# Attention terms of the destinations, spread to the edges by two 256-column products per edge group

## The chip, the cores and the metric

The kernel runs on one core of a Trainium2 chip. The metric is the time of one execution on the device in microseconds (us); lower is better. A core has five engines with instruction streams of their own, which meet only at semaphores: TensorE (matrix products, PE in the profile; PEld is its loading of weights), VectorE (DVE), ScalarE (ACT), GpSimd (POOL) and SyncE (SP, which issues DMAs). SBUF is the working memory of 128 partitions, PSUM the memory of 8 banks into which TensorE writes.

## The reference

One layer of a graph network on 3125 nodes of 256 features and 53125 edges (random ones in both directions and a loop at each node), sorted by destination. A graph attention with 4 heads of 64 channels and a linear attention both read the normalised rows; their results are added to x; then a mixture of 8 experts (top 2, 256 to 1024 to 256) is added.

```python
xn = _layernorm(x)
h = (xn @ W).reshape(n, HEADS, C)
a_src = einsum('nhc,hc->nh', h, att_src); a_dst = einsum('nhc,hc->nh', h, att_dst)
logits = a_src[src] + a_dst[dst]                    # per edge and head
logits = where(logits >= 0, logits, 0.2 * logits)
ex = exp(logits - seg_max[dst])
alpha = ex / segment_sum(ex, dst)[dst]
gat = relu(segment_sum(alpha * h[src], dst) + bias)
x = x + gat + linear_attention(xn)
x = x + experts(_layernorm(x))
```

The change is about `a_dst[dst]` and a second term per destination: a bound that takes the place of `seg_max`. Four heads of each make 8 numbers per destination, which have to reach each of its edges.

## The kernel before, in words

**Setup (0 to about 91 us).** Rows are normalised, turned and projected. Each row of `h` with its 4 source terms goes to a table in DRAM (`h_table`). The 8 destination terms of each node stay in SBUF, in `adc`, arranged as windows of 128 nodes that start every 64 nodes.

**Edge stage (about 91 to 590 us).** The edges form 416 tiles of 128, one edge per partition; 4 tiles are an edge group, and the stage is 104 steps of one group each, written out in order (`steps`). Everything of a step is issued in the order of the code on its engine; semaphores that count steps join the engines.

- GpSimd (line 568): per group 4 indirect gathers of 128 rows out of `h_table` into `gathered`, a ring of 8 groups. A group's gathers wait until TensorE has summed the group 8 before (`summed`).
- ScalarE (`off` 653, `hotT` 662): six groups ahead it makes the one-hot matrix of the group turned (nodes of the window on partitions, 512 edges in columns), `one_hotT`, in two operations of 512 columns. `exps` (680) takes the exponentials of the logits of the group two ahead, 16 columns, twice.
- TensorE (`spread` 825): three groups ahead, four products, one per tile: `one_hotT` of the tile is the weight, the 8 columns of the window in `adc` move. The result, edges on partitions and 8 columns per tile, lies in one of four banks (`ad_bank`). `chain` (835) adds small work in the other half of that bank (`spare_of`): in the steps 12, 14, ... 60 the linear attention of one node tile, later turned rows and gate products. Then come the group's own products (887): weights `one_hot`, moving `gathered`, into `sum_bank`.
- VectorE (`step` 1252), for group n in a step: `weigh(n)` (1173) multiplies gathered rows by their weights, 1024 columns; `logits(n + 2, part 0)` (1161) adds the gathered source terms and the spread terms, and waits for gather and spread; `hot` (1136) makes the one-hot matrix of group n + 5, 512 columns, by comparing lane numbers with the edges' places; in 25 steps a mixed tile is added (1267); then `logits` part 1 (1164), the slope; `add_sums(n - 2)` (1148), two additions into `acc`; `logits` part 2 (1168). At set steps node work follows (`scale` 1186, `merge` 1197, statistics) for batches of up to 4 node tiles that are complete.

VectorE's lane numbers for `hot` lie in PSUM: before the loop line 1320 copies `iota_row` into the columns 128 to 255 of each of the four banks (`lanes`).

**Expert stage (about 634 us to the end).** 53 tiles of rows are gathered, multiplied by the experts' weights and added to the result. The stretch between (590 to 634 us) finishes the last nodes and sorts rows by expert.

## Time and profile before

| | us |
|---|---|
| median of 3 runs (lowest, highest) | 1045.78 (1042.72, 1047.23) |
| profiled execution, its own time | 1045.17 |
| its span, first to last instruction | 1043.3 |

| engine | busy us | share of the span |
|---|---|---|
| TensorE products | 889.9 | 85% |
| TensorE weight loads | 794.4 | 76% |
| GpSimd | 553.2 | 53% |
| VectorE | 503.0 | 48% |
| ScalarE | 398.0 | 38% |

Shares of busy time are averages over stages in which different engines set the pace, so they don't say what sets it in one. For that one reads the idle time in front of an engine's instructions and what ended it: "<-issue" means that the engine waited for nothing that the profile shows, "<-DMA" or an engine's name means that this came last. A form with 1024 columns stands as 128x1024 (partitions x elements). Matrix products in 32-bit numbers run as two passes, so 4 products of the code are 8 in the profile.

### The profile page before, as it was taken

The numbers are of one execution on the slowest core, as the hardware profiler recorded it, in microseconds if no ns is written. First come the engines' busy times: TensorE is split into PE (matmuls) and PEld (weight loads), VectorE is DVE, ScalarE is ACT, GpSimd is POOL, SyncE is SP. The second block draws the span as 40 slices with busy tenths as digits, with TensorE's granted clock in tenths as the row PEclk, the third lists the DMA queues.
The fourth block names the chain that finished last, engine by engine and source line by source line (L and its number), as shares of the span: only waits on it lengthen the run. The fifth ranks groups of instructions, "written<-read, shape, count | busy, mean of one in ns | idle before, by whom it ended". The sixth has DMA issues, their size and how long they took to land. (4 is left out here: it accounts for less than half of the span.)

```text
span 1043.3 us, 18625 instructions
## 1 busy us (share of the span) xinstructions
PE 889.9 (85%) x5126; PEld 794.4 (76%) x5127; DVE 503.0 (48%) x1357; ACT 398.0 (38%) x1098; POOL 553.2 (53%) x572
## 2 busy tenths in 40 slices
PE   6996978678887778878778757999999999999994
PEld 5896867567775667767666646999999999999993
DVE  5789866766676676676676582111111111111111
ACT  3665433343353344343343234333333333333330
POOL 2076777777777777777777132333333333333331
PEclk8997987888789887687768658999999999999997
DMA  7344544455455555455454297565665656565651
GB/s 216 104 128 128 148 138 129 136 154 151 138 147 157 137 149 158 129 157 155 129 152 127 73 305 245 154 198 159 195 176 176 175 177 191 162 200 158 194 157 16
DMA packets 76492, 163.67 MB, mean 157 GB/s; under 512 B 11535, under 2 KB 40867, under 8 KB 76305
## 3 DMA queue, kind: packets, MB, share of 16 engines
q0 software_dynamic: 30144, 69.30, 27.8%
q1 hardware_dynamic: 45729, 93.15, 26.1%
q8 instruction: 25, 0.41, 0.2%
q10 hardware_dynamic: 560, 0.52, 0.1%
q14 instruction: 34, 0.28, 0.1%
HBM read 145.95 MB, written 16.99 MB: 156 GB/s over the span
## 5 line engine op out<-in xcount | busy, mean ns | idle before, releaser
L568 POOL DMA_INDIRECT gathered<-h_table,src_row x416 | 397.0, 954 | 132.5 <-issue 126.4
L887 PE MATMUL bank<-gathered,one_hot 128*128 128x260 f32 x832 | 271.0, 483 | 89.0 <-DVE gathered L1173 88.8
L887 PEld LDWEIGHTS bank<-gathered,one_hot 128*128 128x128 f32 x832 | 190.7, 239 | 136.3 <-issue 102.1
L1660 POOL DMA_INDIRECT out<-y,add_index x53 | 84.4, 1593 | 245.4 <-DVE read_index L1750 122.0
L1682 ACT ACTIVATE hiddenT<-bank,b_slot 128x128 f32<-128x128 f32 x424 | 121.1, 369 | 243.9 <-PE bank L1717 243.7
L1717 PEld LDWEIGHTS bank<-xgT,acc 128*128 128x128 f32 x1696 | 198.5, 193 | 2.6
L1717 PE MATMUL bank<-xgT,acc 128*128 128x128 f32 x1696 | 198.6, 276 | 0.0
L1735 PE MATMUL bank<-w_sb,hiddenT 128*128 x848 | 192.8, 381 | 0.0
L1735 PEld LDWEIGHTS bank<-w_sb,hiddenT 128*128 128x128 f32 x848 | 157.0, 190 | 20.6
L831 PEld LDWEIGHTS bank<-adc,w_sb 128*128 128x128 f32 x832 | 127.4, 219 | 18.8 <-issue 8.7
L1769 DVE CAST add_index<-slot_token 128x1 uint32 (+1 forms) x53 | 8.2, 154 | 270.2 <-PE bank L1735 270.2
L682 ACT ACTIVATE bank<-z 128x16 f32<-128x16 f32 x104 | 19.5, 187 | 293.2 <-DVE z L1168 293.2
L1173 DVE TENSOR_TENSOR gathered<-gathered,bank 128x1024 f32<-128x1024 f32 x104 | 126.1, 1213 | 0.1
L831 PE MATMUL bank<-adc,w_sb 128*128 x832 | 113.5, 264 | 8.7 <-DVE w_sb L1340 8.7
L1148 DVE TENSOR_TENSOR acc<-acc,bank 64x260 f32 x208 | 87.8, 422 | 33.0 <-issue 20.3
L660 ACT ACTIVATE w_sb<-w_sb,minus_lane 128x512 f32<-128x512 int16 x104 | 74.8, 719 | 13.3 <-ACT w_sb L665 4.8
L1161 DVE TENSOR_TENSOR z<-gathered,bank 128x16 f32<-128x16 f32 x104 | 17.8, 171 | 122.0 <-DMA gathered<-h_table,src_row 121.4
L665 ACT ACTIVATE w_sb<-w_sb,ones 128x512 f32<-128x512 f32 x104 | 73.6, 708 | 0.4
L1136 DVE TENSOR_TENSOR one_hot<-bank,beyond 128x512 f32<-128x512 f32 x104 | 70.8, 684 | 0.2 <-DVE acc L1325 0.2
L1648 POOL DMA_INDIRECT xg<-xn_table,read_index x53 | 52.2, 984 | 22.2 <-issue 15.8
L856 PE MATMUL bank<-w_mix,xnT 128*128 128x256 f32 x100 | 31.5, 443 | 0.0
L1757 DVE COPY b_slot<-b_cols 128x8 f32 x53 | 9.4, 177 | 43.1 <-issue 36.9
(237 smaller groups left out, 670.6 us busy)
## 6 DMA issues: line engine op xcount, KB each, us to landing
acc<-in_L_ffn_W SPq DMA_DIRECT2D x53, 1024.0 KB, 6.6
w_sb<-key_table SPq DMA_DIRECT2D x52, 256.0 KB, 3.4
w_sb<-in_L_ffn_W SPq DMA_DIRECT2D x8, 1024.0 KB, 12.4
gathered<-h_table,src_row POOLq DMA_INDIRECT x416, 2.9
h_table<-acc SPq DMA_DIRECT2D x25, 130.0 KB, 2.0
out<-w_sb SPq DMA_DIRECT2D x5, 512.0 KB
xn_table<-w_sb SPq DMA_DIRECT2D x5, 512.0 KB, 4.6
xs<-in_x SPq DMA_DIRECT2D x3, 640.0 KB, 10.6
```

What stands on the lines that cost most here:

```text
L568: pool.indirect_dma_start(gathered[:, r, j, :], None, h_table, bass.IndirectOffsetOnAxis(ap=src_row[:, t:t + 1], axis=0)).then_inc(gather_ ...
L660: act.activation(key_offs, keys[:, q % KEYS, s % KBLK, :], ACT.Abs, bias=minus_lane[:, :]).then_inc(key_off, 1)
L665: act.activation(one_hotT[:, r % HOTS, :, :].rearrange("p a b -> p (a b)"), key_offs, ACT.Relu, bias=ones[:, 0:1], scale=-1.0).then_inc(ho ...
L831: mm = pe.matmul(ad_bank[r % ADS][:, j * 2 * HEADS:(j + 1) * 2 * HEADS], one_hotT[:, r % HOTS, j, :], flat(adc[:, bass.ds(k, 1), :]), star ...
L887: mm = pe.matmul(sum_bank[r % SUMS][:, 0:ROW], one_hot[:, r, j, :], gathered[:, r, j, :], start=(j == 0), stop=(j == G - 1))
L1136: dve.tensor_tensor(one_hot[:, r, :, :], lanes(place).unsqueeze(1).broadcast_to((P, G, P)), local[:, bass.ds(s * G, G)].unsqueeze(2).broad ...
L1148: dve.tensor_tensor(total, total, sum_bank[r % SUMS][part_of, 0:ROW], ALU.add).then_inc(added, 1)
L1173: dve.tensor_tensor(message, message, alpha(r).unsqueeze(3).broadcast_to((P, G, HEADS, C)), ALU.mult).then_inc(weighted, 1)
L1660: pool.indirect_dma_start(out, bass.IndirectOffsetOnAxis(ap=add_index[:, k:k + 1], axis=0), y[:, k, :], None, compute_op=ALU.add).then_inc ...
L1682: op = act.activation(hiddenT[:, k, g * P:(g + 1) * P], bank[1 + 2 * k + half][:, f * P:(f + 1) * P], ACT.Gelu, bias=b1_slot[:, k, g:g + 1])
L1717: mm = pe.matmul(bank[1 + 2 * k + f // 4][:, f % 4 * P:(f % 4 + 1) * P], w1_slot[:, k, c, f * P:(f + 1) * P], xgT[:, k, c * P:(c + 1) * P] ...
L1735: mm = pe.matmul(bank[5 + k][:, 0:D], hiddenT[:, k, f * P:(f + 1) * P], flat(w2_sb[:, bass.ds(e * KF + f, 1), :]), start=(f == 0), stop=(f ...
```

## The change

The spread turns round. Its weight is now the window's 8 columns, repeated 8 times to 64 (`ad_wide`, made by ScalarE, `widen_terms`), and `one_hotT` moves, 256 edges at a time: two products per group, one into the partitions 0 to 63 of the bank and one into 64 to 127. The result has the terms on partitions and the edges in columns. Four VectorE transposes in blocks of 32x32 turn it, one for each 32 partitions, from PSUM into SBUF (`ad_edge`, which takes the place of the output bias `b_o` once that has been added to all rows); after it each edge again has its 8 terms in its own partition. Since the spread now fills the columns 0 to 255 of the bank, the lane numbers leave PSUM: `hot` compares with `iota_row` in SBUF. Weights of the edges and the gate products move within the bank, and the step of a gate product is put on the first step without a mixed tile.

```diff
+COPIES = P // 2 // (2 * HEADS)
+QUAD = 32
...
-        gates[s + 1] = k
+        s += 1
+        while s in mixes:
+            s += 1
+        gates[s] = k
...
+            ad_wide = sb(scope, "ad_wide", [P, HOTS, COPIES, 2 * HEADS])
+            ad_edge = b_o.rearrange("p (a c) -> p a c", a=2)
...
+                    def widen_terms(s):
+                        act.sem_inc(waited, 1)
+                        act.load([win_reg], win[0:1, bass.ds(s, 1)])
+                        k = act.snap(win_reg, min_val=0, max_val=NW - 1)
+                        act.activation(ad_wide[:, s % HOTS, :, :], adc[:, bass.ds(k, 1), :].broadcast_to((P, COPIES, 2 * HEADS)),
+                                       ACT.Copy).then_inc(ad_wide_ready, 1)
...
                             act.wait_ge(ad_ready, n + FAR_ON - HOTS + 1)
+                            widen_terms(s + FAR_ON)
                             hotT(n + FAR_ON, r + FAR_ON)
...
-                        pe.load([win_reg], win[0:1, bass.ds(s, 1)])
-                        k = pe.snap(win_reg, min_val=0, max_val=NW - 1)
+                        pe.wait_ge(ad_wide_ready, n + 1)
                         pe.wait_ge(hotT_ready, n + 1 + AHEAD)
-                        for j in range(G):
-                            mm = pe.matmul(ad_bank[r % ADS][:, j * 2 * HEADS:(j + 1) * 2 * HEADS], one_hotT[:, r % HOTS, j, :],
-                                           flat(adc[:, bass.ds(k, 1), :]), start=True, stop=True)
+                        edges = one_hotT[:, r % HOTS, :, :].rearrange("p b (q e) -> p q b e", e=QUAD)
+                        for half in range(2):
+                            low = half * HALF
+                            mm = pe.matmul(ad_bank[r % ADS][low:low + HALF, 0:2 * P], flat(ad_wide[:, r % HOTS, :, :]),
+                                           edges[:, 2 * half:2 * half + 2, :, :], start=True, stop=True)
...
-                        dve.tensor_tensor(one_hot[:, r, :, :], lanes(place).unsqueeze(1).broadcast_to((P, G, P)),
+                        dve.tensor_tensor(one_hot[:, r, :, :], iota_row[:, :].unsqueeze(1).broadcast_to((P, G, P)),
...
-                        ad = ad_bank[r % ADS][:, 0:G * 2 * HEADS].rearrange("p (j a) -> p j a", j=G)
+                        ad = ad_edge[:, r % 2, :].rearrange("p (j c) -> p j c", c=QUAD)
...
+                        if part_no == -1:
+                            dve.wait_ge(ad_ready, n + 1)
+                            for q in range(P // QUAD):
+                                own = slice(q * QUAD, (q + 1) * QUAD)
+                                dve.transpose(ad_edge[own, r % 2, :],
+                                              ad_bank[r % ADS][own, q % 2 * P:(q % 2 + 1) * P]).then_inc(ad_turned, 1)
+                        elif part_no == 0:
                             dve.wait_ge(gather_done[r], ring_count(n, r))
-                            dve.wait_ge(ad_ready, n + 1)
+                            dve.wait_ge(ad_turned, n * 4 + 4)
...
                         weigh(n, r)
-                        if ahead >= 2:
-                            logits(n + 2, (r + 2) % RING, 0)
+                        logits(n + 2, (r + 2) % RING, -1)
                         if ahead >= 5:
-                            hot(s + 5, (r + 5) % RING, r + 2)
+                            hot(s + 5, (r + 5) % RING)
+                        logits(n + 2, (r + 2) % RING, 0)
...
-                            for r in range(ADS):
-                                dve.tensor_copy(lanes(r), iota_row[:, :]).then_inc(lanes_ready, 1)
...
                         for r in range(2):
-                            for part_no in range(3):
+                            dve.wait_ge(residual_ready, NR)
+                            for part_no in range(-1, 3):
                                 logits(c * NGRP + r, r, part_no)
```

How the instructions stand on VectorE in a plain step of the loop, before. In these rows the name `w_sb` covers all that lies in one large SBUF buffer, `ad_edge` and `one_hotT` among it.

```order
L1173 TENSOR_TENSOR gathered<-gathered,bank 128x4x256 [waits exp_ready]
L1161 TENSOR_TENSOR z<-gathered,bank 128x16 [waits ad_ready,gather_done1]
L1136 TENSOR_TENSOR one_hot<-bank,beyond 128x512
L1163 ISA
L1164 SCALAR_TENSOR_TENSOR z<-z 128x16 [waits logit_step]
```

And the same place in the changed kernel.

```order
L1198 TENSOR_TENSOR gathered<-gathered,bank 128x4x256 [waits exp_ready]
L1181 STREAM_TRANSPOSE w_sb<-bank 32x128 [waits ad_ready]
L1181 STREAM_TRANSPOSE w_sb<-bank 32x128 x3
L1155 TENSOR_TENSOR one_hot<-iota_row,beyond 128x512
L1185 ISA [waits gather_done3]
L1186 TENSOR_TENSOR z<-gathered,w_sb 128x16 [waits ad_turned]
L1188 ISA
L1189 SCALAR_TENSOR_TENSOR z<-z 128x16 [waits logit_step]
```

Four transposes stand behind the weighing, and the comparison has moved ahead of the addition and of its wait for the gather; both inputs of comparison and addition lie in SBUF now.

On TensorE, a step of the loop before, from the spread to the wait for the weighed rows (a step with a turned row in `chain`).

```order
L827 TENSOR_LOAD win
L828 ISA
L831 ISA [waits hotT_ready]
L831 MATMUL bank<-adc,w_sb 128x8 x4
L859 REGISTER_ALU
L861 MATMUL bank<-ident,w_sb 128x128 [waits xn2_ready]
L861 MATMUL bank<-ident,w_sb 128x128
L885 ISA [waits weighted]
```

The same in the changed kernel.

```order
L847 REGISTER_ALU [waits ad_wide_ready]
L851 MATMUL bank<-w_sb,ad_wide 64x256 [waits hotT_ready]
L851 MATMUL bank<-w_sb,ad_wide 64x256
L879 REGISTER_ALU
L881 MATMUL bank<-ident,w_sb 128x128 [waits xn2_ready]
L881 MATMUL bank<-ident,w_sb 128x128
L905 ISA [waits weighted]
```

The register load has gone to ScalarE, and four products of 8 columns became two of 256; the rest of the step keeps its order.

## Rows read from the trace of the kernel before

**Rows 1.** Windows: stretch, length, busy us by engine (instructions), granted clock, DMA

```profile
core 0: us, PE busy (x) PEld busy (x) DVE busy (x) ACT busy (x) POOL busy (x), PEclk, DMA share, GB/s
121.00:577.00 456.00, 364.95 (x1670) 310.40 (x1670) 303.46 (x737) 175.27 (x414) 345.42 (x364) 0.81 0.52 143
634.00:1043.00 409.00, 389.32 (x2650) 363.79 (x2650) 63.06 (x264) 137.14 (x478) 136.58 (x106) 0.98 0.57 167
```

**Rows 2.** Page, groups of instructions: busy, mean ns of one, idle before, what ended it

```profile
L568 POOL DMA_INDIRECT gathered<-h_table,src_row x416 | 397.0, 954 | 132.5 <-issue 126.4
L887 PE MATMUL bank<-gathered,one_hot 128*128 128x260 f32 x832 | 271.0, 483 | 89.0 <-DVE gathered L1173 88.8
...
L831 PE MATMUL bank<-adc,w_sb 128*128 x832 | 113.5, 264 | 8.7 <-DVE w_sb L1340 8.7
...
L1161 DVE TENSOR_TENSOR z<-gathered,bank 128x16 f32<-128x16 f32 x104 | 17.8, 171 | 122.0 <-DMA gathered<-h_table,src_row 121.4
```

**Rows 3.** Waits of GpSimd: us in total, times, longest us

```profile
POOL gathered L568 <- issue: 126.4, 408, 2.4
...
POOL gathered L568 <- PE bank L887: 6.1, 8, 4.0
```

**Rows 4.** Timeline of one plain step: start us, duration us, engine, line, idle before

```profile
405.99 0.95 POOL L568 DMA_INDIRECT gathered<-h_table,src_row  x1 [0.30 <-issue]
...
408.77 0.17 DVE L1161 TENSOR_TENSOR z<-gathered,bank 128x16 f32<-128x16 f32 x1 [1.76 <-DMA gathered<-h_table,src_row]
...
408.86 0.68 DVE L1136 TENSOR_TENSOR one_hot<-bank,beyond 128x512 f32<-128x512 f32 x1
...
409.46 0.17 DVE L1164 SCALAR_TENSOR_TENSOR z<-z 128x16 f32<-128x16 f32 x1
...
410.83 1.22 DVE L1173 TENSOR_TENSOR gathered<-gathered,bank 128x1024 f32<-128x1024 f32 x1
...
410.99 0.95 POOL L568 DMA_INDIRECT gathered<-h_table,src_row  x1 [0.30 <-issue]
...
412.24 0.95 POOL L568 DMA_INDIRECT gathered<-h_table,src_row  x1 [0.30 <-issue]
...
413.76 0.17 DVE L1161 TENSOR_TENSOR z<-gathered,bank 128x16 f32<-128x16 f32 x1 [1.71 <-DMA gathered<-h_table,src_row]
```

**Rows 5.** Timeline: gathers begun beside three long VectorE operations

```profile
319.29 0.68 DVE L1136 TENSOR_TENSOR one_hot<-bank,beyond 128x512 f32<-128x512 f32 x1
319.70 0.95 POOL L568 DMA_INDIRECT gathered<-h_table,src_row  x1 [0.30 <-issue]
...
521.33 1.23 DVE L1186 TENSOR_TENSOR w_sb<-acc,w_sb 128x1024 f32<-128x1024 f32 x1
...
522.24 1.14 POOL L568 DMA_INDIRECT gathered<-h_table,src_row  x1 [0.30 <-issue]
...
525.84 1.22 DVE L1197 SCALAR_TENSOR_TENSOR w_sb<-w_sb 128x1024 f32<-128x1024 f32 x1
...
526.18 1.70 POOL L568 DMA_INDIRECT gathered<-h_table,src_row  x1 [0.30 <-issue]
...
526.97 1.22 DVE L1173 TENSOR_TENSOR gathered<-gathered,bank 128x1024 f32<-128x1024 f32 x1
```

**Rows 6.** Timeline of VectorE's setup: the copies of the lane numbers

```profile
71.19 0.86 DVE L1320 COPY bank<-iota_row 128x128 f32<-128x128 f32 x4
71.96 1.47 DVE L1325 TENSOR_TENSOR acc<-acc,bank 128x1280 f32<-128x1280 f32 x1
```

**Rows 7.** Groups of instructions, 120 to 650 us: the mixed tiles

```profile
L1267 DVE TENSOR_TENSOR w_sb<-xs,bank 128x256 f32<-128x256 f32 x25 | 10.3, 411 | 0.0
```

**Rows 8.** The gathers by line: ns min/median/max, first and last start us

```profile
L568 POOL DMA_INDIRECT gathered<-h_table,src_row x416: 941/946/1696, 51.2 to 577.3; - x139
```

**Rows 9.** Groups of instructions, 51 to 97 us: the first gathers

```profile
L568 POOL DMA_INDIRECT gathered<-h_table,src_row x33 | 33.0, 999 | 15.8 <-issue 11.8 <-PE bank L887 4.0
```

**Rows 10.** Timeline of the stage's end on VectorE

```profile
582.26 0.17 DVE L1161 TENSOR_TENSOR z<-gathered,bank 128x16 f32<-128x16 f32 x1
...
584.19 0.88 DVE L1148 TENSOR_TENSOR acc<-acc,bank 64x260 f32 x2 [0.69 <-PE bank L887]
```

More of the change, by code:

```diff
@@ L346, in gates_at @@
             def gates_at(r):
-                return ad_bank[r % ADS][:, 32:32 + G * NX].rearrange("p (t e) -> p t e", e=NX)
+                return ad_bank[r % ADS][:, 256:256 + G * NX].rearrange("p (t e) -> p t e", e=NX)
             def mixed_tile(s):
@@ L354, in alpha @@
             def alpha(r):
-                return ad_bank[r % ADS][:, 64:64 + G * HEADS].rearrange("p (j h) -> p j h", j=G)
+                return ad_bank[r % ADS][:, 0:G * HEADS].rearrange("p (j h) -> p j h", j=G)
             self_alpha = bank[7][:, 384:384 + NT * HEADS].rearrange("p (t h) -> p t h", t=NT)
@@ L393, in graph_layer @@
             ad_ready = sem("ad_ready")
+            ad_wide_ready = sem("ad_wide_ready")
+            ad_turned = sem("ad_turned")
             logit_step = sem("logit_step")
@@ L660, in off @@
                         act.activation(key_offs, keys[:, q % KEYS, s % KBLK, :], ACT.Abs, bias=minus_lane[:, :]).then_inc(key_off, 1)
+                    win_reg = act.alloc_register("act_win")
+                    def widen_terms(s):
[4 more added lines that the diff above has]
+                                       ACT.Copy).then_inc(ad_wide_ready, 1)
                     def hotT(n, r):
@@ L709, in _ @@
                     with act.Fori(0, passes) as c:
+                        act.wait_ge(windows_ready, c * 2 + 2)
+                        act.sem_inc(waited, 1)
+                        act.wait_ge(pool_ready, 3)
                         for r in range(FAR_ON):
@@ L713, in _ @@
                                 act.wait_ge(ad_ready, c * NGRP + r - HOTS + 1)
+                            widen_terms(r)
                             hotT(c * NGRP + r, r)
@@ L893, in _ @@
                     pe.wait_ge(pool_ready, 3)
-                    pe.wait_ge(lanes_ready, ADS)
                     with pe.Fori(0, passes) as c:
@@ L1132, in _, with hot @@
                     half_regs = [dve.alloc_register(f"dve_half{j}") for j in range(2)]
-                    def hot(s, r, place):
-                        dve.tensor_tensor(one_hot[:, r, :, :], lanes(place).unsqueeze(1).broadcast_to((P, G, P)),
+                    def hot(s, r):
+                        dve.tensor_tensor(one_hot[:, r, :, :], iota_row[:, :].unsqueeze(1).broadcast_to((P, G, P)),
                                           local[:, bass.ds(s * G, G)].unsqueeze(2).broadcast_to((P, G, P)),
@@ L1238, in last_steps @@
                         add_sums(n - 1, s - 1, r - 1)
+                        logits(n + 2, r + 2, -1)
                         logits(n + 2, r + 2, 0)
@@ L1326, in _ @@
                                                   ALU.mult).then_inc(self_ready, 1)
-                        dve.wait_ge(lanes_ready, ADS)
                         dve.wait_ge(self_ready, NR)
@@ L1330, in _ @@
                         for r in range(5):
-                            hot(r, r, 3)
+                            hot(r, r)
                         with dve.If(c == 0):
```

5 lines of the change are left out of this document (removed).

## The prediction

> **What bounds the kernel now.** I read the page first for where the time lies, then the waits of the engines in the stretch that the change touches, then single steps in order of time. The last 409 us are the expert stage; there TensorE is busy 389 us at a granted clock of 0.98 [rows 1]. The change doesn't touch that stage, so it moves as a block. The edge stage before it, 104 steps of one edge group each, is where the edit is, and there no engine of the page looks full: in its 456 us from 121 to 577 TensorE has 365 busy, VectorE 303, GpSimd 345, ScalarE 175 [rows 1]. The waits tell more. VectorE's term addition (L1161) waited 121 us, nearly all of it for gathered rows [rows 2], and TensorE's group products (L887) 89 us, nearly all of it for VectorE [rows 2]. GpSimd, which issues the gathers, waited 126 us on "issue" and only 6.1 us on TensorE, 4.0 of it at one time [rows 3]. "Issue" here is 0.30 us before each of 416 gathers of 954 ns [rows 2, 4]; GpSimd issues one gather after another at a pitch of 1.25 us, 4 x 1.25 = 5.0 us per group, and never stops. The chain is: gather issue, landing, VectorE, TensorE, and only the first link is full. So whatever the change saves on TensorE is worth nothing in itself, and what it adds costs only where it makes a gather start or end later, or where it stands ahead of the first gathers that wait or behind the last one.
>
> **One step in order of time.** Call T the moment at which VectorE's addition for the group two ahead begins, 408.77 in [rows 4]. The last gather of that group began at T - 2.78. The following ones start at T + 2.22 (410.99) and T + 3.47 (412.24), and by the pitch at T - 0.28, T + 0.97 and T + 4.72. VectorE goes on with the one-hot comparison (0.68), the slope, the two sums and the subtraction, and begins weighing at T + 2.06 [rows 4]. An operation of the same 1024 columns holds the engine for 1.13 before the next begins (L1197 to L1173 [rows 5]), so VectorE is idle from about T + 3.2 to the next T, 4.99 after this one.
>
> **The change part by part.** *TensorE.* Eight passes of 8 columns (264 ns mean, L831) go per group and four of 256 columns come, which I price as L887's of 260 columns (483 ns mean) [rows 2]: 2.1 us become 1.9. TensorE is idle for 456 - 365 = 91 us of the stretch [rows 1], so neither sign reaches the gathers: 0. Without that cover the edit would be worth 104 x 0.2 = 21 us at most.
>
> *ScalarE.* One register load and one copy of 64 columns a step: the two 16-column ones and the two 512-column ones of a step don't fill it (175 of 456 us [rows 1]), and terms are widened three steps before TensorE asks: 0.
>
> *VectorE, transposes.* Four per group, each 32 partitions by 128 columns out of PSUM. The trace has none. Start to start an operation takes between 0.09 us (16 columns, L1161 to L1136 [rows 4]) and 0.60 us (512 columns, L1136 to L1164 [rows 4]). The nearest row is the four 128-column copies of L1320, which go in this change: 71.19 to 71.96, 0.19 us each [rows 6]. I take p = 0.19, so 0.77 us per group, and keep both ends. *The limit:* without the comparison between them the slope begins 0.2 after the addition and not 0.69, so weighing begins at T + 1.57, the transposes at T + 2.70 and the comparison, now behind them, at T + 2.70 + 4p; with its 0.60 a plain step fills 3.3 + 4p. Mixed tiles (25 of 0.41, of which 0.08 overlap [rows 7]) and node work (ten of 1.2, and in smaller pieces about as much again, some 28 us) add 0.4 per step on average. 3.7 + 4p reaches 5.0 at p = 0.32. Below that VectorE's idle time hides the transposes; above it VectorE becomes the bound.
>
> *VectorE, the comparison's first operand.* This edit I weigh most. L1136 read its lane numbers from a PSUM bank; now they come from iota_row in SBUF, like its second operand. The trace shows what gathers do beside both kinds. Beside the present comparison a gather that began 0.41 us into it took 0.95 [rows 5]. Beside an operation with both operands in SBUF a gather doesn't get on: L1197 ran from 525.84 to 527.06, the gather begun at 526.18 took 1.70 and ended at 527.88, 0.82 after it. L1186 ended at 522.56, the gather begun at 522.24 took 1.14 and ended at 523.38, again 0.82 after it [rows 5]. A normal gather takes 0.946 [rows 8]. So a gather is held when the point 0.13 us behind its start falls into such an operation, until the operation ends. For a comparison of 0.68 that is a window of 0.55 us against a gather pitch of 1.25. With the phase taken as spread out, a comparison hits a gather with chance 0.44 and costs half of 0.55: 0.55 x 0.55 / (2 x 1.25) = 0.121 us. 99 comparisons run in the loop: 12.0 us, all of it on the full link.
>
> The Trainium skill (SBUF — State Buffer, "Who interferes with whom") says that a VectorE instruction with two SBUF inputs contends with a GpSimd instruction that reads SBUF, and infers that descriptor generation is spared, since it needs the write side. By that inference the 12 us would be nothing. The two gathers above disagree with the inference and agree with the first half (1.70 and 1.14 against 0.946), so I keep the 12.
>
> *The phase.* At p = 0.19 the comparison of a plain step starts at T + 3.46 and a gather at T + 3.47: a full hit of 0.54. The hit delays the next gathers, so in the following step that gather lies half a microsecond later and mostly clears; a plain run would hit every second time. At p = 0.23 or more the gather is past its point and a plain step is free; a mixed step, 0.33 later, is free in both cases. Late landings and node work shift T against the gathers all along. That is why I take the spread-out value, between none and one in two. The Trainium skill (VectorE: DVE Perf Modes, "The three transpose paths") gives 311 ns for a VectorE transpose of 128x128 in bf16; no run here shows one yet. By it p would be near 0.22, at the edge of the free side, and the sum would lean toward rival B.
>
> *Node work.* L1186 and L1197, about 1.23 us each, ten long ones, already hold gathers: the mean of 954 against the median of 946 over 416 gathers [rows 2, 8] is 3.3 us, of which the 33 gathers up to 97 us have 33 x (999 - 946) = 1.7 [rows 9]. As these operations start about half a microsecond earlier in their step, their hits are drawn anew: window 1.10, 1.10 x 1.10 / 2.5 = 0.48 each, 4.8 in place of 1.6: +3.2, between -1.6 and 11 - 1.6 = +9.4.
>
> *Ahead of the loop.* VectorE's setup ends in the first weighing, and gather 33 waited 4.0 us for the first products [rows 9]. There the copies of L1320 go (-0.77 [rows 6]), two groups' transposes come (8 x 0.19 = 1.54) and two waits for the last of them (0.1 each): +1.0. The setup's own comparisons hold a few early gathers, which these 4.0 hide.
>
> *Behind it.* The last gather began at 577.3 [rows 8] and by T - 2.78 had landed near 580.1, but its addition began only at 582.26: VectorE was late [rows 10]. The last transposes (0.77) lie in that chain; the sums behind waited 0.69 for TensorE [rows 10], which covers part. I take +0.4, between 0 and 0.77.
>
> *Sum.* 12.0 + 3.2 + 1.0 + 0.4 = +16.6. The profiled execution took 1045.17 (span 1043.3, 1.9 around it): 1061.8. The median of the runs shown, 1045.78, lies 0.6 above that execution, well inside the uncertainty of the terms; I forecast 1062.
>
> **The rivals.**
> B, no hits, not slower: the comparison falls between two gathers in nearly every step, because p is 0.23 or more and each landing sets the phase anew; the point is p against 0.23. For it: VectorE's wait for a gather ties its phase to the gathers in most steps. Against it: landings scatter and mixed steps differ by 0.33. What is left is 1.0 + 0.4: 1047.
> C, a hit every second step: p near 0.19 and the phase locked on it: 50 x 0.55 = 27 in place of 12, 15 more than the forecast: 1077. For it: the arithmetic of plain steps; against it: the 25 mixed steps.
> D, VectorE becomes the bound: p above 0.32. At the upper end of 0.60, 99 x (3.7 + 2.4 - 5.0) = 110: 1155; at 0.40 some 30: 1076. Against it: 128-column rows lie near 0.19.
> E, faster: nothing on GpSimd's issue shrinks, and the one wait that could (4.0) stands behind VectorE's setup, which grows.
>
> **How the numbers follow.** Forecast (A) 0.58, B 0.17, C 0.15, D 0.07, E 0.03. A alone covers 1053 to 1070. The range leaves out E, half of B, and D's upper part: 1047 to 1082. Under 0.5% (5.2 us), about what a measurement of this kernel can tell from no change, lie most of B and a little of A: same 0.18; slower 0.79; faster 0.03.
>
> **What would show it.** In the changed profile the gathers' mean rises from 954 to about 990 ns with their median still at 946, and those above 0.97 end 0.82 after a comparison from iota_row; GpSimd still waits on "issue"; the last gather begins near 593 in place of 577; a transpose's start to start is about 0.2; the expert stage keeps its 409 us. I am wrong if gathers beside the new comparison still take 0.95 (B), if GpSimd starts to wait for TensorE's products while VectorE has no idle left (D), or if the expert stage moves.

## The result: slower by 8%, and VectorE sets the pace

The changed kernel takes 1130.9 us (median of 8 runs, 1129.7 to 1134.6), the kernel before 1044.7 beside it (8 runs, 1042.7 to 1049.6): a ratio of 1.0825, with a 95% interval of 1.0803 to 1.0848. The forecast was 1062, with a range up to 1082. So the direction was right and the size wrong: the measured loss is 86 us where 16.6 were worked out. Of the experiments' runs, one of e7 (1114.9 us) lies 2% above the fastest of its kernel; it counts as a slow run, and the figures of e7 leave it out.

Where the time went, from the profiled executions (spans 1043.3 and 1128.1 us; the weighing of L1173 is L1198 now):

| stretch | before | after | difference |
|---|---|---|---|
| start to the first weighing | 91.05 | 94.42 | +3.4 |
| first to last weighing (103 steps) | 494.05 | 573.82 | +79.8 |
| last weighing to the end | 458.2 | 459.9 | +1.7 |

Nearly all of it is in the edge stage. The windows of that stage and of the expert stage come first, to be held against [rows 1]: length, busy us (and instructions) of PE, PEld, DVE, ACT and POOL, granted clock, DMA share, GB/s.

```profile
121.00:660.00 539.00, 367.09 (x1364) 230.53 (x1362) 449.20 (x1152) 204.36 (x527) 365.89 (x368) 0.83 0.45 124
720.00:1128.00 408.00, 392.13 (x2650) 365.52 (x2650) 62.77 (x261) 136.84 (x478) 134.62 (x104) 0.98 0.57 165
```

The expert stage is what it was: 392 us of TensorE work in 408 us at a granted clock of 0.98. In the edge stage VectorE went from 303 busy us in 456 (67%) to 449 in 539 (83%). The groups of instructions on the page answer to [rows 2]: busy us and mean ns of one, then the idle time ahead and what ended most of it.

```profile
L573 POOL DMA_INDIRECT gathered<-h_table,src_row x416 | 413.4, 994 | 173.3 <-issue 119.0
L907 PE MATMUL bank<-gathered,one_hot 128*128 128x260 f32 x832 | 279.5, 494 | 171.1 <-DVE gathered L1198 170.6
...
L1181 DVE STREAM_TRANSPOSE w_sb<-bank 32x128 f32<-32x128 f32 x416 | 130.0, 313 | 9.8
L1167 DVE TENSOR_TENSOR acc<-acc,bank 64x260 f32 x208 | 88.0, 423 | 73.8 <-issue 60.8
...
L851 PE MATMUL bank<-w_sb,ad_wide 128*64 128x256 f32 x416 | 78.4, 462 | 9.4 <-DVE w_sb L1363 9.4
```

Three things are to be read here. The gathers' mean rose to 994 ns; the forecast said about 990. The transposes are busy 130.0 us. And the two sums into `acc` (L1167) stand behind 60.8 us of "issue", a wait that the prediction took for a constant of the step. The row of the term addition, from the groups of VectorE's instructions, has lost its wait for gathers:

```profile
L1186 DVE TENSOR_TENSOR z<-gathered,w_sb 128x16 f32<-128x16 f32 x104 | 17.8, 171 | 0.2
```

It waited 121.4 us for gathers before [rows 2] and 0.2 us in all now. The waits of GpSimd turned the other way, against [rows 3] (us in total, times, longest):

```profile
POOL gathered L573 <- issue: 119.0, 379, 2.3
POOL gathered L573 <- PE bank L907: 54.3, 37, 7.4
```

GpSimd waits 54.3 us for TensorE's products, which wait for VectorE. That is the sign that the prediction gave for its rival D: VectorE has no idle time left, and gathers, the full link before, are now ahead of their use and stopped by the ring of 8 groups. The last gather begins 58 us later than before (635.3 against 577.3), the last weighing 83 us later.

One plain step in order of time shows what fills it, to be held against [rows 4]. A start here may lie before the end of the row above it: neighbouring operations overlap a little.

```profile
470.01 1.22 DVE L1198 TENSOR_TENSOR gathered<-gathered,bank 128x1024 f32<-128x1024 f32 x1
471.15 1.34 DVE L1181 STREAM_TRANSPOSE w_sb<-bank 32x128 f32<-32x128 f32 x4
...
472.53 0.69 DVE L1155 TENSOR_TENSOR one_hot<-iota_row,beyond 128x512 f32<-128x512 f32 x1
...
472.79 1.25 POOL L573 DMA_INDIRECT gathered<-h_table,src_row  x1 [0.30 <-issue]
...
473.14 0.17 DVE L1186 TENSOR_TENSOR z<-gathered,w_sb 128x16 f32<-128x16 f32 x1
473.34 0.17 DVE L1189 SCALAR_TENSOR_TENSOR z<-z 128x16 f32<-128x16 f32 x1
...
474.20 0.88 DVE L1167 TENSOR_TENSOR acc<-acc,bank 64x260 f32 x2 [0.69 <-issue]
475.11 0.17 DVE L1193 TENSOR_TENSOR z<-z,w_sb 128x16 f32<-128x16 f32 x1
475.31 1.22 DVE L1198 TENSOR_TENSOR gathered<-gathered,bank 128x1024 f32<-128x1024 f32 x1
```

From weighing to weighing 5.30 us pass, and 0.69 of them, ahead of the sums, are VectorE's only idle time. Start to start: weighing 1.14, four transposes 1.38 (0.345 each), comparison 0.61, addition 0.20, slope with the wait behind it 0.86, sums 0.91, subtraction 0.20. Of the 78 steps that begin between 121 and 560 us the median is 5.31 and the mean 5.61, above the 5.0 in which GpSimd makes a group.

What VectorE needed for a step before is seen only where gathered rows lay ready, just behind the setup:

```profile
98.91 1.22 DVE L1173 TENSOR_TENSOR gathered<-gathered,bank 128x1024 f32<-128x1024 f32 x1
100.04 0.17 DVE L1161 TENSOR_TENSOR z<-gathered,bank 128x16 f32<-128x16 f32 x1
100.12 0.68 DVE L1136 TENSOR_TENSOR one_hot<-bank,beyond 128x512 f32<-128x512 f32 x1
100.72 0.17 DVE L1164 SCALAR_TENSOR_TENSOR z<-z 128x16 f32<-128x16 f32 x1
101.10 0.88 DVE L1148 TENSOR_TENSOR acc<-acc,bank 64x260 f32 x2 [0.22 <-issue]
102.01 0.17 DVE L1168 TENSOR_TENSOR z<-z,bank 128x16 f32<-128x16 f32 x1
102.10 1.22 DVE L1173 TENSOR_TENSOR gathered<-gathered,bank 128x1024 f32<-128x1024 f32 x1
```

3.19 us. So the change added 2.11 us to VectorE's plain step, and the prediction had 0.77 for the transposes. Compared operation by operation: transposes 1.38; the wait and slope ahead of the sums 0.86 in place of 0.38, which is 0.48; the addition, beside which the comparison used to run, 0.12; the weighing, which used to begin 0.09 behind the subtraction and now begins 0.20 behind it, 0.11. Together 2.09.

### The profile page after: what moved, and what is told of

It is laid out like the page before. It is cut to its first block and busy times, and to the rows that moved or that the text cites. A ratio compares the mean times of both kernels' runs of the same rounds, so it can differ in the third digit from the quotient of the medians.

```text
span 1128.1 us, 18321 instructions
## 1 busy us (share of the span) xinstructions
PE 883.7 (78%) x4710; PEld 699.2 (62%) x4711; DVE 647.3 (57%) x1769; ACT 420.6 (37%) x1202; POOL 569.6 (50%) x572
## 5 line engine op out<-in xcount | busy, mean ns | idle before, releaser
L573 POOL DMA_INDIRECT gathered<-h_table,src_row x416 | 413.4, 994 | 173.3 <-issue 119.0
L907 PE MATMUL bank<-gathered,one_hot 128*128 128x260 f32 x832 | 279.5, 494 | 171.1 <-DVE gathered L1198 170.6
L907 PEld LDWEIGHTS bank<-gathered,one_hot 128*128 128x128 f32 x832 | 193.4, 243 | 245.1 <-issue 208.5
L1181 DVE STREAM_TRANSPOSE w_sb<-bank 32x128 f32<-32x128 f32 x416 | 130.0, 313 | 9.8
L1167 DVE TENSOR_TENSOR acc<-acc,bank 64x260 f32 x208 | 88.0, 423 | 73.8 <-issue 60.8
L1198 DVE TENSOR_TENSOR gathered<-gathered,bank 128x1024 f32<-128x1024 f32 x104 | 127.0, 1222 | 3.2
L851 PE MATMUL bank<-w_sb,ad_wide 128*64 128x256 f32 x416 | 78.4, 462 | 9.4 <-DVE w_sb L1363 9.4
L1155 DVE TENSOR_TENSOR one_hot<-iota_row,beyond 128x512 f32<-128x512 f32 x104 | 71.8, 693 | 3.6 <-DVE acc L1349 0.5
L851 PEld LDWEIGHTS bank<-w_sb,ad_wide 128*64 128x64 f32 x416 | 23.7, 155 | 55.0 <-issue 53.2
L1781 DVE COPY b_slot<-b_cols 128x8 f32 x53 | 9.7, 183 | 46.9 <-issue 39.8
L674 ACT ACTIVATE ad_wide<-adc 128x64 f32 x104 | 26.4, 254 | 13.3 <-issue 13.3
```

Of the source, the lines that this page charges most:

```text
L573: pool.indirect_dma_start(gathered[:, r, j, :], None, h_table, bass.IndirectOffsetOnAxis(ap=src_row[:, t:t + 1], axis=0)).then_inc(gather_ ...
L851: mm = pe.matmul(ad_bank[r % ADS][low:low + HALF, 0:2 * P], flat(ad_wide[:, r % HOTS, :, :]), edges[:, 2 * half:2 * half + 2, :, :], start ...
L907: mm = pe.matmul(sum_bank[r % SUMS][:, 0:ROW], one_hot[:, r, j, :], gathered[:, r, j, :], start=(j == 0), stop=(j == G - 1))
L1167: dve.tensor_tensor(total, total, sum_bank[r % SUMS][part_of, 0:ROW], ALU.add).then_inc(added, 1)
L1181: dve.transpose(ad_edge[own, r % 2, :], ad_bank[r % ADS][own, q % 2 * P:(q % 2 + 1) * P]).then_inc(ad_turned, 1)
L1198: dve.tensor_tensor(message, message, alpha(r).unsqueeze(3).broadcast_to((P, G, HEADS, C)), ALU.mult).then_inc(weighted, 1)
```

## The experiments

The theory after the result: VectorE is the bound, by two terms of about the same rank: transposes that take 0.345 each (because, by the theory, each lies in another block of 32 partitions), and a register load ahead of the sums (the two numbers that say where in `acc` they go) that the comparison used to cover and no longer stands in front of. The rivals: the gathers that the comparison from SBUF holds cost the time; the transposes cost by what they move, however they are cut; or the spread on TensorE does it. The table gives the outcome; each ratio is to the kernel before, run on the same chip. "Held" is what the gathers that begin behind 97 us took above 946 ns each (the expectations below say 20, 10.8 and 3.1 for 18.7, 9.9 and 2.1: they add up times rounded to 0.01 us, and the 20 counts the earlier gathers too), "load" the idle time ahead of the sums put down to "issue", "gather" the addition's wait for gathers, "step" a plain step of VectorE where that sets the pace (for before, just behind the setup); all in us of the profiled execution. A plain step is the shortest that comes often; steps with node work or a mixed tile are longer.

| | median us | ratio (95%) | held | load | gather | step |
|---|---|---|---|---|---|---|
| before | 1044.7 | 1 | 2.1 | 20.3 | 121.4 | 3.19 |
| the change | 1130.9 | 1.0825 (1.0803 to 1.0848) | 18.7 | 60.8 | 0 | 5.31 |
| e1 load early | 1072.6 | 1.0261 (1.0225 to 1.0297) | 15.6 | 3.0 | 0 | 4.74 |
| e2 comparison behind | 1073.6 | 1.0269 (1.0242 to 1.0297) | 13.1 | 11.0 | 0 | 4.71 |
| e3 no transposes | 1063.1 | 1.0148 (1.0111 to 1.0185) | 19.3 | 58.0 | 68.5 | - |
| e4 one transpose | 1057.6 | 1.0112 (1.0083 to 1.0142) | 9.9 | 52.9 | 43.6 | - |
| e5 and lanes in PSUM | 1049.5 | 1.0034 (1.0014 to 1.0055) | 1.9 | 49.6 | 38.7 | - |
| e6 before, lanes in SBUF | 1048.8 | 1.0028 (1.0011 to 1.0045) | 6.1 | 20.2 | 127.1 | - |
| e7 blocks alike | 1104.0 | 1.056 (three runs, 1.045 to 1.057) | 44.5 | 40.8 | 19.0 | 4.70 |
| e8 all of these | 1048.9 | 1.0023 (1.0009 to 1.0038) | 1.0 | 21.4 | 83.8 | - |
| e9 before, load uncovered | 1048.2 | 1.0023 (1.0003 to 1.0042) | 1.5 | 55.1 | 67.1 | - |

**e1: the register load, issued a step's part earlier.**

```diff
-                    def add_sums(n, s, r):
+                    def load_halves(s):
                         dve.load(half_regs, halves[0:1, bass.ds(s, 1), :])
...
                         logits(n + 2, (r + 2) % RING, -1)
+                        if s > 1:
+                            load_halves(s - 2)
                         if ahead >= 5:
                             hot(s + 5, (r + 5) % RING)
```

> The changed kernel, with one instruction moved: VectorE's load of the two register values for the sums stands ahead of the comparison instead of directly ahead of the sums. Theory V (VectorE is full: a plain step of 5.31 us is 1.14 weighing, 1.38 transposes, 0.61 comparison, 0.20 addition, 0.87 slope and register load, 0.91 sums, 0.21 subtraction; 0.49 of it is the register load that the comparison used to cover): the wait of 0.69 us ahead of the sums falls to about 0.2, a plain step to about 4.8, under the gathers' 5.0, and the time to about 1085 us (1075 to 1095). Rival L (the comparison with both inputs in SBUF holds gathers): the holds stay, no change, about 1131. Rival P (TensorE's products come too late for GpSimd, which waited 54 us for them): no change, about 1131.

Measured: 1072.6 us, 58 less than the change, with all transposes in place. A step in order of time:

```profile
475.00 1.34 DVE L1184 STREAM_TRANSPOSE w_sb<-bank 32x128 f32<-32x128 f32 x4
476.38 0.75 DVE L1155 TENSOR_TENSOR one_hot<-iota_row,beyond 128x512 f32<-128x512 f32 x1
477.05 0.16 DVE L1189 TENSOR_TENSOR z<-gathered,w_sb 128x16 f32<-128x16 f32 x1
477.24 0.17 DVE L1192 SCALAR_TENSOR_TENSOR z<-z 128x16 f32<-128x16 f32 x1
477.55 0.88 DVE L1170 TENSOR_TENSOR acc<-acc,bank 64x260 f32 x2
478.45 0.18 DVE L1196 TENSOR_TENSOR z<-z,w_sb 128x16 f32<-128x16 f32 x1
```

The sums begin 0.31 behind the slope, where they began 0.86 behind it. The waits put down to "issue" fell from 60.8 to 3.0 us, and the time by the same 58: the load lay fully on the path. I had expected some 12 us less of a gain. VectorE is still the bound (no wait for gathers): a plain step takes 4.74, but with node work and mixed tiles the mean behind the first ten steps is 5.06, against 4.99 before. Most of the 27 us that are left lie in the first ten steps, whose rows lie ready: 45.7 us against 30.2.

**e2: the comparison behind the addition again, in the change otherwise as it is.**

```diff
                         logits(n + 2, (r + 2) % RING, -1)
+                        logits(n + 2, (r + 2) % RING, 0)
                         if ahead >= 5:
                             hot(s + 5, (r + 5) % RING)
-                        logits(n + 2, (r + 2) % RING, 0)
```

> The changed kernel, with the comparison put back behind the addition, as in the kernel before; transposes and SBUF operands stay. Theory V: the comparison covers the register load again, a plain step is 1.14 + 1.38 + 0.1 + 0.09 + 0.61 + 0.38 + 0.91 + 0.21 = 4.8 us and the time about 1080 us (1070 to 1095). Rival L: the comparison now begins right behind the landing of a gather, where it meets fewer gathers; the 20 us of holds go, about 1111. Rival P: no change, about 1131.

Measured: 1073.6, as much of a gain as e1 (57 us). So it is the order that uncovers the load: with the comparison between addition and slope the wait is covered, the load itself unmoved.

**e3: no transposes and no wait for them.** The additions read the place in SBUF that the transposes would have filled (both of their operands stay in SBUF; where the expectation says that they read PSUM, it is inexact), so the destination terms are left out of the logits.

```diff
-                            for q in range(P // QUAD):
-                                own = slice(q * QUAD, (q + 1) * QUAD)
-                                dve.transpose(ad_edge[own, r % 2, :], ...)
...
-                            dve.wait_ge(ad_turned, n * 4 + 4)
```

> The changed kernel without the four transposes: the additions read the spread's result in PSUM as it lies, so the edges get terms of other edges and the result is not the reference's. Everything else of the change stays. Theory V: a plain step loses 1.38 us and comes to 3.9, the gathers set the pace again at 5.0, GpSimd's waits for TensorE go; what is left over the kernel before is what the comparison holds back: 1050 to 1065. Rival L: the holds (20 us over 946 ns in all) are the cost and stay, but they cannot make 86 us; if gathers stay the bound by their holds alone, above 1110. Rival P: no change, about 1131.

Measured: 1063.1. The addition's row from the groups of instructions:

```profile
L1182 DVE TENSOR_TENSOR z<-gathered,w_sb 128x16 f32<-128x16 f32 x104 | 18.2, 175 | 68.9 <-DMA gathered<-h_table,src_row 68.5
```

The wait for gathers is back: without the transposes GpSimd is the bound again, though the load still stands uncovered (58.0 us of it). What is left then is about the cost of held gathers: 1.48% of 1046 are 15.5 us (11.6 to 19.3), held gathers rose by 19.3 - 2.1 = 17.2. The prediction's 12.0 + 3.2 lies in that interval, and the last gather begins at 595.4 (it said 593). The rival that held gathers cost the 86 us falls: they cost a fifth.

**e4: one transpose of 128x128 in place of four of 32x128.** The spread makes four products of 32 output partitions each and 128 columns, so that one instruction turns the whole; the comparison still reads SBUF.

```diff
-                        for half in range(2):
-                            mm = pe.matmul(ad_bank[r % ADS][low:low + HALF, 0:2 * P], ..., edges[:, 2 * half:2 * half + 2, :, :])
+                        for q in range(P // QUAD):
+                            mm = pe.matmul(ad_bank[r % ADS][q * QUAD:(q + 1) * QUAD, 0:P], ..., edges[:, q, :, :])
...
+                            dve.transpose(ad_edge[:, r % 2, :], ad_bank[r % ADS][:, 0:P]).then_inc(ad_turned, 1)
```

> The changed kernel with one transpose of 128 partitions by 128 columns per group in place of four of 32 partitions: TensorE makes four products of 128 columns with 32 weights' columns each, so that every 32 partitions have their edges in the same 128 columns. It computes the same. Theory V: one transpose takes about 0.3 us like each of the four, a plain step falls from 5.31 to about 4.3, the gathers set the pace again: 1050 to 1070. Rival: a transpose costs by what it moves, 128 partitions four times as much as 32: then one takes 1.3 us and the time stays at about 1131. Rival P: TensorE moves as many columns and loads twice the weights, so the time is not below 1131.

Measured: 1057.6, 73 us less than the change. The transpose and the addition, from the groups of instructions:

```profile
L1178 DVE STREAM_TRANSPOSE w_sb<-bank 128x128 f32<-128x128 f32 x104 | 32.4, 311 | 0.1
L1182 DVE TENSOR_TENSOR z<-gathered,w_sb 128x16 f32<-128x16 f32 x104 | 18.0, 173 | 44.5 <-DMA gathered<-h_table,src_row 43.6
```

One instruction of 128 partitions takes 311 ns, as long as one of 32 partitions (313 ns in the change), though it moves four times as much: cost by what is moved falls. The addition waits 43.6 us for gathers, so VectorE is off the path. Nor is it the spread, which here has even more products.

**e5: e4 with the lane numbers in PSUM again.**

```diff
+            def lanes(r):
+                return ad_bank[r % ADS][:, 128:128 + P]
...
-                        dve.tensor_tensor(one_hot[:, r, :, :], iota_row[:, :].unsqueeze(1).broadcast_to((P, G, P)),
+                        dve.tensor_tensor(one_hot[:, r, :, :], lanes(place).unsqueeze(1).broadcast_to((P, G, P)),
```

> The one-transpose kernel (1057.6 us, 1.1% above before), with the comparison's lane numbers back in PSUM: columns 128 to 255 of each of the four banks, free now, as in the kernel before. It computes the same. Theory L2 (with VectorE no longer full, what is left is the comparison holding gathers: 10.8 us over 946 ns behind 97 us against 3.1 in the kernel before, and the later first sums): the holds fall to about 3 us and the time to 1046 to 1051 us. Rival: what is left of the 12 us is something else (TensorE's four small products, ScalarE's copies): unchanged at about 1057.

Measured: 1049.5, 8.1 us less than e4, and the held time fell by the same amount, 9.9 to 1.9. With GpSimd the bound, each microsecond by which the comparison holds a gather is one of the total.

**e6: the kernel before, with only the comparison's operand in SBUF.**

```diff
-                        dve.tensor_tensor(one_hot[:, r, :, :], lanes(place).unsqueeze(1).broadcast_to((P, G, P)),
+                        dve.tensor_tensor(one_hot[:, r, :, :], iota_row[:, :].unsqueeze(1).broadcast_to((P, G, P)),
```

> The kernel before, with one edit of the change alone: the comparison reads its lane numbers from iota_row in SBUF and no longer from PSUM; the order of VectorE's work, and the spread, stay. Theory H (an operation with two SBUF inputs holds a gather whose start falls into it): the comparison here begins right behind the landing of a gather, 0.1 to 0.8 us after T, where in a plain step no gather starts (they start 0.28 before T and 0.97 after it), so hits come only in the steps in which a landing is late or VectorE is behind: 3 to 9 us more, 1048 to 1055. If phase didn't count, by the spread-out value: 12 us more, 1057. Rival N (the comparison's operands don't matter to the gathers): 1045, holds as in the kernel before.

Measured: 1048.8, +2.9 us (1.2 to 4.7), not the 12 of a spread-out phase; the held time rose by 4.0; 19 gathers end behind a comparison. Two gathers beside their comparisons:

```profile
302.51 0.68 DVE L1136 TENSOR_TENSOR one_hot<-iota_row,beyond 128x512 f32<-128x512 f32 x1
...
303.00 1.02 POOL L568 DMA_INDIRECT gathered<-h_table,src_row  x1 [0.30 <-issue]
...
307.16 0.68 DVE L1136 TENSOR_TENSOR one_hot<-iota_row,beyond 128x512 f32<-128x512 f32 x1
...
308.07 0.94 POOL L568 DMA_INDIRECT gathered<-h_table,src_row  x1 [0.30 <-issue]
```

The gather that begins 0.49 into the comparison takes 1.02 and ends 0.83 behind it; the one that begins after it takes 0.94. In the order of before the comparison follows the landing of a gather (the addition in front of it waits for one in 90 of the 104 steps), and so falls at much the same place between two others. What the operand costs depends on where the comparison stands.

**e7: the change with all four transposes in the partitions 0 to 31.** They read the first 32 partitions and write to a place that nobody reads; the additions take lane numbers in place of the destination terms.

```diff
-                        ad = ad_edge[:, r % 2, :].rearrange("p (j c) -> p j c", c=QUAD)
+                        ad = iota_row[:, :].rearrange("p (j c) -> p j c", c=QUAD)
...
-                                own = slice(q * QUAD, (q + 1) * QUAD)
-                                dve.transpose(ad_edge[own, r % 2, :],
-                                              ad_bank[r % ADS][own, q % 2 * P:(q % 2 + 1) * P]).then_inc(ad_turned, 1)
+                                dve.transpose(dst_rows[0:QUAD, q * P:(q + 1) * P],
+                                              ad_bank[r % ADS][0:QUAD, q % 2 * P:(q % 2 + 1) * P]).then_inc(ad_turned, 1)
```

> The changed kernel, with the four transposes all reading and writing in the partitions 0 to 31 (a dead buffer takes their results); the additions read constant numbers in SBUF in their place, so the result is not the reference's. Number and size of all VectorE's instructions are unchanged. Theory Q (an operation that starts in another block of 32 partitions than the one ahead of it waits until that has finished, so the four transposes don't overlap): from the first to the second transpose it is about 0.21 us as between the copies of the kernel before, not 0.345; three of the four starts gain, 0.4 us per step, and the time falls by 35 to 45 us to about 1090. The Trainium skill states such a rule (VectorE: DVE Perf Modes, Two Vector instructions with no wait between them). Rival: a transpose fills and empties alone whatever its partitions: 0.345 stays and the time stays at about 1131.

Measured: 1104.0 us, 27 us less than the change. Rows of two steps in order of time:

```profile
478.02 0.89 DVE L1180 STREAM_TRANSPOSE dst_rows<-bank 32x128 f32<-32x128 f32 x4
...
478.85 0.64 DVE L1155 TENSOR_TENSOR one_hot<-iota_row,beyond 128x512 f32<-128x512 f32 x1
479.22 1.09 POOL L573 DMA_INDIRECT gathered<-h_table,src_row  x1 [0.30 <-issue]
...
481.47 1.22 DVE L1221 SCALAR_TENSOR_TENSOR w_sb<-w_sb 128x1024 f32<-128x1024 f32 x1
...
481.86 1.65 POOL L573 DMA_INDIRECT gathered<-h_table,src_row  x1 [0.30 <-issue]
```

The four take 0.89 together (the next operation begins 0.83 behind the first), 0.205 from start to start: the same instruction, the same count and size, 0.14 less each. So it is the change of block that costs, and a plain step of VectorE fell to 4.70. The time, though, missed what I expected (about 1090): below 5.0 GpSimd is the bound again, and here VectorE's operations struck the gathers more than anywhere, 85 of them, 44.5 us in all, 75 of them behind a comparison (the gather at 479.22 ends 0.82 behind the comparison, the one at 481.86 as much behind L1221, which is node work). The profiled execution took 1092.6, 46.9 above before, of which 44.5 - 2.1 = 42.4 are held gathers. The other two runs took 1104.0 and 1104.9; why these were slower than the profiled one stays open.

**e8: e5 with the comparison behind the addition.** One transpose, lane numbers in PSUM, the load covered: nearly all that the change cost VectorE and the gathers is taken back, and the spread kept in e4's form, four products of 128 columns.

> One transpose per group, lane numbers in PSUM, and the comparison behind the addition: the change's spread in the order of the kernel before. It computes the same. Theory V and L2 together: VectorE has idle time in every step, nothing holds gathers beyond what the kernel before has, and the gathers' 5.0 us per group set the pace: the kernel before plus about 1 to 2 us of later first sums, 1045 to 1050. It can't be faster by more than the noise, since GpSimd's issue is unchanged. Rival: TensorE's lower share lets the stage run ahead and the time is below 1040.

Measured: 1048.9, a ratio of 1.0023 (1.0009 to 1.0038): no faster than before. TensorE's busy time fell from 889.9 to 841.8 us, which saves nothing, because GpSimd's issue of gathers is the bound and has the same 416 to make; VectorE waits 83.8 us for them.

This run also shows the block of partitions at another place. Subtraction and weighing, in a step of the setup that has no sums and in a step of the loop that has them:

```profile
93.16 0.17 DVE L1195 TENSOR_TENSOR z<-z,w_sb 128x16 f32<-128x16 f32 x1
93.25 1.21 DVE L1200 TENSOR_TENSOR gathered<-gathered,bank 128x1024 f32<-128x1024 f32 x1
...
105.64 0.18 DVE L1195 TENSOR_TENSOR z<-z,w_sb 128x16 f32<-128x16 f32 x1
105.85 1.22 DVE L1200 TENSOR_TENSOR gathered<-gathered,bank 128x1024 f32<-128x1024 f32 x1
```

The weighing reads PSUM from partition 0. In the first pair the last operation that read PSUM was the one transpose, from partition 0, and the weighing begins 0.09 behind the subtraction; in the second it was the second sum, from partition 64, and it begins 0.21 behind. In the changed kernel the setup's pairs too take 0.21, where the last transpose reads from partition 96, and in e7, with all transposes in partitions 0 to 31, 0.09.

**e9: the kernel before with the comparison ahead of the addition**, as in the change (with a wait for the spread in front of it, which the addition had).

```diff
+                        if ahead >= 5:
+                            dve.wait_ge(ad_ready, n + 3)
+                            hot(s + 5, (r + 5) % RING, r + 2)
                         if ahead >= 2:
                             logits(n + 2, (r + 2) % RING, 0)
-                        if ahead >= 5:
-                            hot(s + 5, (r + 5) % RING, r + 2)
```

> The kernel before, with the change's order alone: the comparison (lane numbers still in PSUM) stands ahead of the addition and of its wait for the gather. Theory V: the wait ahead of the sums rises from 0.21 to about 0.69 us in most steps, 45 us or more in all, as in the changed kernel, but VectorE has 1.7 us idle per step, so the time stays within 0.3% of before, 1043 to 1049. Rival R (the uncovered register load costs its 0.49 us per step wherever it stands): 45 to 50 us more, about 1093.

Measured: 1048.2, a ratio of 1.0023 (1.0003 to 1.0042). The waits of VectorE's sums and addition (us in total, times, longest):

```profile
DVE z L1161 <- DMA gathered<-h_table,src_row: 67.1, 65, 2.1
DVE acc L1148 <- issue: 55.1, 81, 2.4
...
DVE acc L1148 <- PE bank L887: 19.6, 21, 1.9
```

The order alone uncovers the load (55.1 us in place of 20.3), and costs next to nothing: the addition's wait for gathers shrinks from 121.4 to 67.1 instead. The same 55 us are free here and cost 58 in the change. A wait has a price only on the engine that is full.

## Why the prediction was wrong

**Right: what bounds the kernel before.** GpSimd's issue did, and nothing on TensorE could be gained: with nearly all added costs taken away e8 is no faster than before. The expert stage moved by 1.7 us only.

**Near in size, but off the path: held gathers.** The mean of 994 ns (forecast 990) at a median of 946 stands in the changed profile:

```profile
L573 POOL DMA_INDIRECT gathered<-h_table,src_row x416: 940/946/1942, 51.8 to 635.3; - x139
```

The gather at 472.79 ends at 474.04, 0.82 behind its comparison, as predicted; so do, to within 0.01, all 62 gathers above 0.97 behind 97 us, 53 of them behind a comparison (13.9 us over 946 ns each, where 12.0 were worked out) and 9 behind node work (4.6 against 2.0 before, +2.6 for +3.2). e3 gives 15.5 us (11.6 to 19.3) for the whole term against 15.2 worked out. That the size comes so near is in part luck: with the same operand held gathers sum to 6.1 us in e6 and 44.5 in e7, by where the comparison stood, and in e3 the comparison's part is 16.1, while node work's is about what it was before. And the term would have been the loss only with GpSimd as the bound. In the changed kernel the ring is full, GpSimd waits anyway, and held gathers land long before VectorE asks. The inference in the Trainium skill that the prediction set against the trace (SBUF — State Buffer, "Who interferes with whom") doesn't hold for these gathers, by e4 and e5: the operand alone is worth 8 us. Which part of a gather is held, the reading of its row numbers in SBUF or the making of its descriptors, no run here shows.

**Wrong: "VectorE, transposes" and "The limit", by which VectorE stays under 5.0.** This is the step that failed, in three terms of one sum. First, p. I took 0.19 from the copies of L1320 [rows 6], which share their partitions and overlap; the transposes change the block of 32 partitions each time, don't overlap and take 0.345: 1.38 per step for 0.77. The bound above, 0.60, held. Second, the fixed 3.3. It contains the load at its covered price of 0.21, while the same paragraph moved the comparison away that covers it. The trace of before had the other price, in a step near the stage's end that has no comparison:

```profile
570.32 0.17 DVE L1164 SCALAR_TENSOR_TENSOR z<-z 128x16 f32<-128x16 f32 x1
571.17 0.88 DVE L1148 TENSOR_TENSOR acc<-acc,bank 64x260 f32 x2 [0.68 <-issue]
```

0.68 where a step with the comparison has about 0.2. I wrote that the slope begins "0.2 after the addition and not 0.69" and booked the half microsecond as gained; it came back as a wait one instruction later. Third, 0.11 for the weighing, which no longer overlaps with what stands ahead of it.

With these three in it the prediction's own formula gives 3.7 + 1.38 + 0.48 + 0.11 = 5.67 for the mean step, and 5.61 was measured. By the same formula neither of the two large terms alone would have cost a later step much: 3.7 + 1.38 is 5.08 (e1, with the transposes and without the load, shows 5.06), and 3.7 + 0.77 + 0.48 is 4.95. Together they cross the 5.0 by 0.6, and each step pays that. A fourth thing was missing altogether: the first ten steps found their rows gathered during the setup and took 30.2 us before; with VectorE full they take 50.1. So 20 of the 79.8 us lie in the first ten steps, and 60, or 0.64 each, in the other 93. Rival D named the place and set its point at p = 0.32; at the p of 0.345 its formula would have given 99 x 0.08 = 8 us, since the load and these first steps were not in it.

**Ahead of the loop.** +3.4 for +1.0. The transposes of two groups stand one behind the other there:

```profile
90.40 1.34 DVE L1181 STREAM_TRANSPOSE w_sb<-bank 32x128 f32<-32x128 f32 x4
91.78 0.18 DVE L1186 TENSOR_TENSOR z<-gathered,w_sb 128x16 f32<-128x16 f32 x1
...
92.40 1.35 DVE L1181 STREAM_TRANSPOSE w_sb<-bank 32x128 f32<-32x128 f32 x4
...
94.42 1.22 DVE L1198 TENSOR_TENSOR gathered<-gathered,bank 128x1024 f32<-128x1024 f32 x1
```

2 x 1.38 in place of 1.54 are 1.2 of the 2.4 that are missing; the rest was not taken apart. The step of 0.4 behind the loop can't be told from the lateness of VectorE as a whole.

**Left open:** why single waits of 1.0 to 2.4 us stand ahead of the sums. In e1, with the load moved forward, none is left but the one ahead of the last sums, so they belong to the load or to where it stands; what makes it longer there no run shows. Open too is the spread of e7's runs.

## What to carry to other kernels

When an order is changed on an engine that is nearly full, list what the moved operation covered (register loads behind it included) and look in the trace for a step in which it is absent: there the uncovered price stands. Count an engine's idle time as cover only up to its end; two additions that each fit can cross it together. And price a repeated small operation by a row that repeats it in the same way, across the same blocks of partitions.

## What the runs showed of the hardware

Four VectorE transposes of 32x128, each in another block of 32 partitions, begin 0.345 us after one another; in one block 0.205 (e7); one of 128x128 takes 0.31 and lets the next operation begin after 0.23 (e4). The Trainium skill (VectorE: DVE Perf Modes, "Two Vector instructions with no wait between them") has a rule that fits: an instruction that reads or writes SBUF or PSUM from another block of 32 partitions than the last one that read or wrote the same memory waits until all earlier ones have finished. The runs agree and show the price, 0.14 us for each transpose; the weighing, whose PSUM read at partition 0 now follows the sums' at partition 64, pays about 0.11 (e8 has both cases). The 311 ns that the same page gives under "The three transpose paths", for bf16, were measured here in 32-bit numbers, as 313 and 311, but the p of 0.22 worked out from them holds only where the block stays the same.

A register load on VectorE shows as 0.69 us ahead of the next operation where only small operations stand in front of it, and as 0.21 where one of 512 columns stands two in front of it; over a stage of 104 steps that made 58 us (e1). A gather that meets a VectorE operation with both inputs in SBUF ends about 0.82 us behind that operation: so do all those above 0.97 us behind 97 us, in every version (0.81 to 0.84). What it costs depends on where the operations fall between the gathers: held gathers sum to 6.1 us in e6, 9.9 in e4, 19.3 in e3, 44.5 in e7.
